# Graph attention layer on one core: queries and residual taken from stored columns of x, in a new order of the loop

### What does this kernel compute?

```python
k = (h @ Wk.T + bk).reshape(n, H, DK)
q = (h @ Wq.T + bq).reshape(n, H, DK)
v = (h @ Wv.T + bv).reshape(n, H, DK)
k = jnp.einsum('nhd,hde->nhe', k, rel_att)
v = jnp.einsum('nhd,hde->nhe', v, rel_msg)
score = jnp.einsum('ehd,ehd->eh', q[dst], k[src]) * rel_pri / sqrt_dk
m = jax.ops.segment_max(score, dst, num_segments=n)
ex = jnp.exp(score - m[dst])
z = jax.ops.segment_sum(ex, dst, num_segments=n)
attn = ex / z[dst]
agg = jax.ops.segment_sum(v[src] * attn[:, :, None], dst, num_segments=n)
t = agg.reshape(n, D_OUT)
trans = t @ Wa.T + ba
alpha = jax.nn.sigmoid(skip)
return trans * alpha + h * (1.0 - alpha)
...
x = _layernorm(x + _L0_gnn_ref(x, src, dst, ...), axis=-1)
```

### What was edited?

The projection makes only keys and values, and also stores the transposed x (x_columns, f32), which it had in any case on chip. In each visit the queries of chunk c+2 are made by PE from 128 stored columns of x (`queries`) and split into three bf16 parts by ACT and DVE. The residual is summed into the output product by PE, from stored columns of x times a diagonal matrix, with the bias as a bf16 product of three rows; ACT copies the sum out (`collect`) and gets the row sum from the same copy, where DVE made the addition before. The order of the `visit` functions of PE, ACT and DVE is new. q_rows and res_rows are gone.

```diff
             def project(t):
...
-                    for kh in range(2):
-                        last = nc.tensor.matmul(bank[6 + t.par][:, j * D:(j + 1) * D],
-                                                xT[:, t.par, (2 * j + kh) * P:(2 * j + kh + 1) * P],
-                                                wq[:, kh], start=(kh == 0), stop=(kh == 1))
...
+            def queries(k):
+                pe.wait_ge(yy_rdy, k.plus(-R3).at())
+                pe.wait_ge(mlT_cp, k.at())
+                pe.wait_ge(xw_in[k.slot], k.landed())
+                pe.nop(nofuse=True)
+                nc.tensor.matmul(WFA, ones_b[0:3, :], bq3[:, :], start=True, stop=False)
+                for kh in range(2):
+                    last = nc.tensor.matmul(WFA, xw[:, k.slot, kh], wq[:, kh], start=False, stop=(kh == 1))
+                last.then_inc(q_mm, 1)
...
             def spread_q(k, q):
...
-                    pe.wait_ge(q_in[k.slot], k.landed())
+                    pe.wait_ge(q_low, k.at())
...
             def finish_mm(p):
...
-                nc.tensor.matmul(WFB, tT[:, 0:P], wa[:, 0], start=True, stop=False)
-                nc.tensor.matmul(WFB, tT[:, P:2 * P], wa[:, 1], start=False, stop=True).then_inc(y_mm, 1)
+                pe.wait_ge(xr_in[p.slot], p.landed(16, 1))
+                pe.nop(nofuse=True)
+                nc.tensor.matmul(WFB, ones_b[0:3, :], ba3[:, :], start=True, stop=False)
+                for kh in range(2):
+                    nc.tensor.matmul(WFB, tT[:, kh * P:(kh + 1) * P], wa[:, kh], start=False, stop=False)
+                for kh in range(2):
+                    last = nc.tensor.matmul(WFB[:, kh * P:(kh + 1) * P], xr[:, p.slot, kh], rdiag[:, :],
+                                            start=False, stop=(kh == 1))
+                last.then_inc(y_mm, 1)
...
             def visit(c, ahead=2):
                 p, n1, n2 = c.plus(-1), c.plus(1), c.plus(2)
+                onehot_unit(c, 0, ahead)
                 tails_T(c)
-                onehot_unit(c, 0, ahead)
+                if ahead >= 1:
+                    spread_q(n1, 3)
+                if ahead >= 2:
+                    codes_T(n2)
                 onehot_unit(c, 1, ahead)
                 if ahead >= 1:
-                    spread_q(n1, 3)
+                    spread_q(n1, 4)
                 carries_T(c)
-                if ahead >= 1:
-                    spread_q(n1, 4)
-                onehot_unit(c, 2, ahead)
-                onehot_unit(c, 3, ahead)
-                if ahead >= 2:
-                    codes_T(n2)
+                if ahead >= 2:
+                    masks_T(n2)
                 if ahead >= 1:
                     spread_q(n1, 5)
+                onehot_unit(c, 2, ahead)
+                finish_T(p, 1 + ahead)
+                onehot_unit(c, 3, ahead)
+                if ahead >= 1:
                     spread_q(n1, 6)
-                if ahead >= 2:
-                    onehotT_unit(n2, 0)
-                    masks_T(n2)
+                finish_mm(p)
                 if ahead >= 1:
                     spread_q(n1, 7)
                 if ahead >= 2:
+                    onehotT_unit(n2, 0)
                     onehotT_unit(n2, 1)
-                finish_T(p, 1 + ahead)
-                if ahead >= 2:
+                    queries(n2)
                     onehotT_unit(n2, 2)
-                    spread_q(n2, 0)
-                finish_mm(p)
                 aggregate(c, 0)
                 if ahead >= 2:
                     onehotT_unit(n2, 3)
                 aggregate(c, 1)
                 aggregate(c, 2)
                 if ahead >= 2:
+                    spread_q(n2, 0)
                     spread_q(n2, 1)
+                aggregate(c, 3)
+                if ahead >= 2:
                     spread_q(n2, 2)
-                aggregate(c, 3)
...
+            def store_columns(t, node):
+                act.wait_ge(x_Tc, t.done(credit=2))
+                act.dma_start(bass.AP(xT_dram.tensor, node, [[NX, P], [P * NX, 2], [1, 2 * P]]),
+                              xT[:, t.par].rearrange("p (a n) -> p a n", a=2)).then_inc(xT_out[t.par], 16)
...
+            def query_high(k):
+                act.wait_ge(q_mm, k.at())
+                act.wait_ge(q_edge, k.plus(-R3).at(NQ))
+                nc.scalar.activation(qs[:, k.slot, 0], WFA, ACT.Copy).then_inc(q_hi, 1)
+
+            def query_middle(k):
+                act.wait_ge(q_rest, k.at())
+                nc.scalar.activation(qs[:, k.slot, 1], q_left[:, :], ACT.Copy).then_inc(q_mid, 1)
+
+            def collect(p):
+                act.wait_ge(y_mm, p.at())
+                act.wait_ge(fin_done, p.plus(-R3).at())
+                act.wait_ge(out_done, p.plus(-R3).at(32))
+                nc.scalar.activation(yy[:, p.slot], WFB, ACT.Copy, accum_out=ln[:, p.slot, 5:6]).then_inc(yy_rdy, 1)
...
-            def residual(p):
-                v.wait_ge(y_mm, p.at())
-                v.wait_ge(xr_in[p.slot], p.landed(16, 1))
-                v.wait_ge(out_done, p.plus(-R3).at(16))
-                v.tensor_tensor(yy[:, p.slot], xr[:, p.slot], WFB, ALU.add).then_inc(yy_rdy, 1)
+            def query_rest(k):
+                v.wait_ge(q_hi, k.at())
+                v.wait_ge(q_low, k.plus(-1).at())
+                v.tensor_tensor(q_left[:, :], WFA, qs[:, k.slot, 0], ALU.subtract).then_inc(q_rest, 1)
+
+            def query_low(k):
+                v.wait_ge(q_mid, k.at())
+                v.wait_ge(q_rest, k.at())
+                v.tensor_tensor(qs[:, k.slot, 2], q_left[:, :], qs[:, k.slot, 1], ALU.subtract).then_inc(q_low, 1)
...
```

More of the change, by code:

```diff
@@ L167, in gnn_program @@
         kvs = on_kv(2, 4748, [P, 2, 2, 2 * D])
-        res = on_kv(2, 6796, [P, 2, 2, D]) if 6796 + 1024 <= SLOT else on_kv(1, 6700, [P, 2, 2, D])
-        assert 2 * T + 3 * SM <= 2700 and 6796 <= SLOT and SM <= 300 and 6700 + 1024 <= SLOT
+        assert 2 * T + 3 * SM <= 2700 and 6796 <= SLOT and SM <= 300
         ident = sb("ident", [P, P])
@@ L219, in gnn_program @@
         mlT = sb("mlT", [H, R3, 2 * P])
-        xr = sb("xr", [P, R3, D])
+        xw = sb("xw", [P, R3, 2, P])
+        xr = sb("xr", [P, R3, 2, P])
+        rdiag = sb("rdiag", [P, P])
+        q_left = sb("q_left", [P, D])
+        ones_b = sb("ones_b", [P, P], BF16)
+        bq3 = sb("bq3", [3, D], BF16)
+        ba3 = sb("ba3", [3, D], BF16)
+        row_pick = sb("row_pick", [P, 3])
+        split = sb("split", [3, 3, D])
+        split_b = sb("split_b", [3, 2, D], BF16)
         qs = sb("qs", [P, R3, 3, D], BF16)
@@ L269, in gnn_program @@
         kv_out = [sem("kv_out0"), sem("kv_out1")]
[L270 to L277, removed]
+        xT_out = [sem("xT_out0"), sem("xT_out1")]
         idx_in = [sem(f"idx_in{b}") for b in range(R3)]
-        q_in = [sem(f"q_in{b}") for b in range(R3)]
+        xw_in = [sem(f"xw_in{b}") for b in range(R3)]
         xr_in = [sem(f"xr_in{b}") for b in range(R3)]
@@ L312, in gnn_program @@
         q_used = event("q_used", NQ)
+        q_mm = event("q_mm")
+        q_hi = event("q_hi")
+        q_rest = event("q_rest")
+        q_mid = event("q_mid")
+        q_low = event("q_low")
         tail_rdy = event("tail_rdy")
@@ L396, in _, with load_edges @@
             sp.wait_ge(pads_in, 256)
[L397 to L402, removed]
+            def load_edges(c, s):
                 first = sp.value_load(base_i[0:1, bass.ds(s, 1)], min_val=0, max_val=EP - RW)
                 second = sp.snap(first + 1)
-                rows = sp.value_load(query_i[0:1, bass.ds(s + 2, 1)], min_val=0, max_val=N * QW)
                 sp.wait_ge(q_used, c.plus(-R3).at(NQ))
@@ L412, in load_chunk, with columns, load_nodes @@
                     .then_inc(idx_in[c.slot], 16)
-                sp.wait_ge(q_edge, c.plus(-R3).at(NQ))
+            def columns(at):
+                return bass.AP(xT_dram.tensor, at, [[NX, P], [P * NX, 2], [1, P]])
+            def load_nodes(c, s):
+                at = sp.value_load(query_i[0:1, bass.ds(s + 2, 1)], min_val=0, max_val=N)
+                sp.wait_ge(q_mm, c.plus(-R3).at())
                 sp.nop(nofuse=True)
-                sp.dma_start(qs[:, c.slot].rearrange("p k d -> p (k d)"), rows1(q_dram, rows)).then_inc(q_in[c.slot], 16)
+                sp.dma_start(xw[:, c.slot], columns(at)).then_inc(xw_in[c.slot], 16)
             def load_residual(c, s):
-                rows = sp.value_load(res_i[0:1, bass.ds(s + 2, 1)], min_val=0, max_val=N * D)
+                at = sp.value_load(query_i[0:1, bass.ds(s + 2, 1)], min_val=0, max_val=N)
                 sp.wait_ge(yy_rdy, c.plus(-R3).at())
                 sp.nop(nofuse=True)
-                sp.dma_start(xr[:, c.slot], rows1(res_dram, rows)).then_inc(xr_in[c.slot], 16)
+                sp.dma_start(xr[:, c.slot], columns(at)).then_inc(xr_in[c.slot], 16)
             def carry_sums(c, s):
@@ L450, in _ @@
             for k in range(R3):
-                load_chunk(Chunk(0, k), k)
+                load_edges(Chunk(0, k), k)
```

(127 more changed lines are left out.)

86 lines of the change are left out of this document (24 added, 62 removed).

### What did one profiled run look like?

One profiled execution on the slowest core, in us unless ns is written; L12 is line 12 of the kernel. 1 busy time (PEld: TensorE's weight loads), 2 busy tenths in 40 slices (PEclk: granted clock), 3 DMA queues, 4 the chain that ended last, 5 costly groups with the idle time before them and its releaser, 6 DMA issues.

```text
span 2326.6 us, 53836 instructions
## 1 busy us (share of the span) xinstructions
PE 2150.2 (92%) x12384; PEld 1480.5 (64%) x12384; DVE 2058.1 (88%) x4715; ACT 1054.8 (45%) x3213; POOL 1544.9 (66%) x1663
## 2 busy tenths in 40 slices
PE   7999959999999999999999999999999999999996
PEld 5666636666666666666666666666666666666665
DVE  7776749999999999999999999999999999999996
ACT  2333334444444444444444444444444444444443
POOL 8000057777777777777777777777777777777772
PEclk9999979999999999999999999999999999999998
DMA  6777768888888888888888888888888888888883
GB/s 192 258 255 261 253 201 247 247 250 247 247 248 249 249 250 250 249 248 248 250 247 247 247 250 248 249 249 249 249 247 250 248 247 248 251 247 249 249 246 112
DMA packets 290564, 565.69 MB, mean 243 GB/s; under 512 B 70358, under 2 KB 176883, under 8 KB 290529
## 3 DMA queue, kind: packets, MB, share of 16 engines
q0 software_dynamic: 126848, 415.04, 60.2%
q1 hardware_dynamic: 122161, 92.62, 12.5%
q10 hardware_dynamic: 41536, 57.82, 7.2%
HBM read 464.81 MB, written 102.24 MB: 244 GB/s over the span
## 4 chain that ended last, share of the span: by engine, by line
POOL 37%; PE 35%; issue 16%; DMA 8%; DVE 3%; POOLq 1%; ACT 0%; DVEq 0%; SPq 0%; ACTq 0%
POOL kv L600 37%; PE bank L761 10%; DMA kv<-kv_rows,src_l 7%; PE bank L657 7%; PE bank L731 5%; PE bank L661 4%; PE bank L778 2%; PE bank L779 2%; PE bank L717 1%; PE bank L771 1%; PE bank L647 1%; PE bank L701 1%; DVE tn L1332 1%; DVE tu L1307 1%; DVE kv L1342 0%
## 5 line engine op out<-in xcount | busy, mean ns | idle before, releaser
L600 POOL DMA_INDIRECT kv<-kv_rows,src_l x1575 | 1497.1, 951 | 737.5 <-issue 464.0
L761 PE MATMUL bank<-kv,onehot 128*128 128x264 f32 x3150 | 785.8, 398 | 4.0 <-DVE kv L1349 0.9
L761 PEld LDWEIGHTS bank<-kv,onehot 128*128 128x128 f32 x3150 | 593.3, 195 | 134.5 <-issue 30.8
L1257 DVE TENSOR_TENSOR prod<-kv,bank 128x512 f32<-128x512 f32 x840 | 530.4, 640 | 146.1 <-DMA kv<-kv_rows,src_l 105.2
L731 PE MATMUL bank<-qs,onehotT 128*128 128x256 bf16 x4725 | 635.9, 277 | 3.1 <-DVE prod L1257 3.1
L731 PEld LDWEIGHTS bank<-qs,onehotT 128*128 128x128 bf16 x4725 | 432.2, 99 | 133.2 <-issue 46.6
L1264 DVE TENSOR_REDUCE score<-prod 128x32 f32<-128x1024 f32 (+1 forms) x420 | 472.6, 1146 | 0.1
L1342 DVE TENSOR_TENSOR kv<-kv,bank 128x1024 f32<-128x1024 f32 (+1 forms) x420 | 472.2, 1146 | 0.3 <-ACT bank L992 0.3
L972 ACT ACTIVATE onehot<-bank 128x512 f32<-128x512 f32 (+1 forms) x420 | 235.4, 561 | 231.9 <-PE bank L701 231.7
L1024 ACT ACTIVATE yy<-yy,ln 128x256 f32<-128x256 f32 x107 | 64.2, 600 | 505.5 <-DVE ln L1374 505.5
L981 ACT ACTIVATE onehotT<-bank 128x512 bf16<-128x512 f32 (+1 forms) x420 | 231.4, 552 | 0.9 <-PE bank L717 0.9
(11 more groups left out here) (211 smaller groups left out, 2121.4 us busy)
## 6 DMA issues: line engine op xcount, KB each, us to landing
kv<-kv_rows,src_l POOLq DMA_INDIRECT x1575, 3.8
kv_rows<-kv ACTq DMA_DIRECT2D x49, 512.0 KB, 2.8
qs<-q_rows SPq DMA_DIRECT2D x105, 192.0 KB
q_rows<-kv ACTq DMA_DIRECT2D x49, 384.0 KB, 3.3
sum_rows<-acc SPq DMA_DIRECT2D x105, 132.0 KB
result<-yy SPq DMA_DIRECT2D x107, 128.0 KB
last_rows<-yy SPq DMA_DIRECT2D x107, 128.0 KB
xr<-res_rows SPq DMA_DIRECT2D x105, 128.0 KB, 3.5
```

The source lines that it names most:

```text
L600: pool.indirect_dma_start(out=kv[:, c.slot, g, 0:2 * D], out_offset=None, in_=kv_dram, in_offset=bass.IndirectOffsetOnAxis(ap=src_l[:, c.s ...
L761: last = nc.tensor.matmul(ps_agg[:, 0:WC], onehot[:, g], kv[:, c.slot, g, D:D + WC], start=(g == 0), stop=(g == G - 1))
L1257: v.tensor_tensor(prod[:, q // 2 % 2, g0 % 4:g0 % 4 + gn], kv[:, k.slot, g0:g0 + gn, 0:D], ps_q[(k.slot * NQ + q) % 3][:, 0:gn * D].rearra ...
```

### How fast was the old version?

| what | value |
|---|---|
| time, median of 3 | 2332.42 us |
| the profiled execution's own time | 2328.48 us |
| its span in the profile | 2326.6 us |
| mean granted clock of TensorE | 0.968 |
| PE busy | 2150.2 us (92%) |
| DVE busy | 2058.1 us (88%) |
| ACT busy | 1054.8 us (45%) |
| POOL busy | 1544.9 us (66%) |
| memory traffic | 565.69 MB, 243 GB/s on average |

### What was predicted before the run?

The prediction took PE and bytes at 243 GB/s to bound the projection, and PE, replacing POOL, the loop: 2332 - 76 + 63 + 3, about 2320 us, leaned to 2310 us for pipeline tails, range 2252 to 2365.

### What happened to the run time?

New time over old: 0.9675, so faster.

The changed kernel took 2255.68 us, the median of 4 runs (2251.74 to 2265.6), against 2333.02 us for the kernel before (4 runs): a ratio of 0.9675, 95% interval 0.9638 to 0.9712. That is about 77 us less.

A forecast was written before the change was run, and what follows sets the result against it.

The forecast's parts named there:

- That PE would replace POOL as the limit of the loop: Loop: PE needs 19.1 us plus some waits, taken as 19.35 us a visit; 105 x 0.6 = 63 us more.
- the forecast's sum (2320): Whole kernel: 2332 - 76 (projection) + 63 (loop) + 3 (set-up and first queries), about 2320 us, leaned down to 2310.
- The other case of the forecast: Loop: PE fits under POOL's 18.75 us a visit, giving 2258 us; no chance of its own stated.
- That PE gains 1.7 us a visit: Loop: a query product, two f32 products half as wide and two short bf16 ones add 1.7 us to PE.
- that its busy time holds tails: PE's busy time holds pipeline tails that packing removes, so the forecast leans from about 2320 to 2310 us.
- That PE limits the projection: Projection: PE nearly full, 192.6 us busy of 210; the query product removed is 2.05 us a tile.
- That a tile would then take 4.2 us: Projection: 1024 KB at 243 GB/s is 4.3 us, so about 4.2 us a tile; 49 x 1.55 = 76 us less.
- 3 us more had been expected: Before the loop: set-up and the first two chunks' queries add 3 us.
- DVE's part in it: Projection: DVE's work on queries and residual goes with the query product; no time given for it.
- That POOL limits the loop before the change: Loop: POOL issues a gather every 1.25 us without a gap, so a visit is 15 x 1.25 = 18.75 us.
- That the order would hide the waits: Loop: the new order starts output rows sooner and should hide most of PE's 0.9 us a visit for tn.
- The slow case of the prediction: Loop: PE packs badly behind the longer query chain PE-ACT-DVE-ACT-DVE; 19.8 us a visit, 2370 us; no chance of its own stated.

### Why was the prediction half right and its size wrong?

The kernel became 77 us faster. The main cause: the query product of the projection on PE is gone. Put back alone into the changed kernel, it brought 90 us back (2345.2 us against 2255.7 us), and a tile of 256 rows took 5.60 us again instead of 3.87. The loop carries the same work, split over the visits (a visit is the work on one chunk of edges), for 13.5 us in all.

- **That PE would replace POOL as the limit of the loop, at 19.35 us a visit (a need of 19.1 us and 0.25 us of waits), for 63 us more in all,** is the step that failed. A visit takes 18.96 us and the loop cost 13.5 us. POOL stayed the limit: in the changed kernel, as before, its 15 gathers a visit follow each other without a gap, none more than 0.32 us after the end of the one before. PE's work just fits under that row. PE was busy 600.0 of 600 us and had no recorded wait; with 0.87 us a visit of its new work left out, it stood idle 29 us of 600, and the kernel took 2263.9 us, no less.
- **The sizes in that step:** 0.25 us a visit was for waits that did not come, 0.14 us for a need of PE put at 19.1 us where 18.96 us was enough, and 0.07 us for a visit of today put at 18.75 us that measures 18.82. That is about 48 us in 105 visits, of the 64 us by which the forecast's sum (2320) missed; the rest lies in the projection and its hand-over. The 0.13 us that a visit did grow is in POOL's own gathers: 31 of 475 were longer than 1.0 us, against 17 of 479 before.
- **The other case of the forecast,** that PE fits under POOL's row, gave 2258 us, and this is what came about, at 2255.7 us. That the number is so near is in part luck: this case left out the 13.5 us of the longer gathers, and the projection with its hand-over gave about 17 us more than it had counted.
- **That PE gains 1.7 us a visit** was about right, and that its busy time holds tails was a good doubt, to which only 10 us were given. In the changed kernel's timeline the query product with its bias takes 1.27 us (1210.04 to 1211.31 us) and the output product with residual and bias 1.62 us (1207.45 to 1209.07). The output product alone took 1.17 us in the kernel before and 0.87 us with only the order changed, each the median of 32 visits. So the new work is 1.7 to 2.0 us, and the old work fits in 17.2 us or less where its busy time had been read as 17.4. How much of that difference is tails, and how much the clock (0.99 in the window read, 1.00 in the changed kernel), no run separates.
- **That PE limits the projection** was right: PE was busy 140 of 140 us (60 to 200 us) both before and after, and 49 x 1.73 = 85 us went.
- **That a tile would then take 4.2 us, for the queues would carry 243 GB/s,** was wrong. A tile takes 3.87 us, PE's own time. With 384 KB a tile stored again, 1408 KB as before, the queues carried 374 GB/s and the kernel took 2252.9 us, the same. A rate seen behind a PE limit is a demand, not a capacity. The forecast also took 5.75 us a tile for today; the timeline says 5.60. Both together made 76 us of 85. A further 5 us came from the shorter hand-over to the first gather, where 3 us more had been expected.
- **DVE's part in it** was named and left out of the sum. With the query product alone taken from the kernel before, the kernel took 2268.6 us against 2328.1: a tile then took about 4.3 us, with DVE busy 128.3 of 140 us on six operations a tile. The first gather came 61.6 us sooner, not 89.9; the rest came only with the other removals of the change.
- **That POOL limits the loop before the change** was right. A gather started every 1.25 us without a wait. The new order alone on the kernel before changed the time by only +0.19% (0.10 to 0.29).
- **That the order would hide the waits** was right, and its weight was not seen. With the loop in the old order and the new work set in late, the kernel took 2598.7 us, 22.2 us a visit. The slow case of the prediction, 19.8 us a visit and 2370 us, named this mechanism and sized it at a fraction.

The Trainium skill, Perfetto Trace Analysis, Identifying the Most-Contended Engine, says that the busy time of matmuls is no good measure of how close TensorE is to its limit, and that the busy share of weight loads is better. This case's traces bear out the first half: matmuls were busy 17.5 us of a visit of 18.82 us before, and 1.7 us or more of new work fitted in for 0.13 us. They do not show the second half: from 900 to 1500 us weight loads were busy 386 us before and 432 us after, 64% and 72%, and at 72% PE already had no idle time.

### What carries over to other kernels?

Work moved from a stage where an engine is full into a loop where another engine sets the pace is nearly free as long as the receiving engine's work, packed without waits, stays under that pace; here 1.7 to 2.0 us a visit cost 0.13 us. Which engine sets the pace is read from the one whose row has no gap and does not shorten when the others are relieved; that a chain of waits names an engine for 97% does not settle it when two engines are without a gap. Before a transfer rate is used as a limit, look whether some engine in that stage was full, since the rate then only follows it. And new links in a software pipeline (product, copy, rest, copy, rest, spread) must be placed with the order of the queues in view: the same instructions took 18.96 us or 22.2 us a visit.

### What did the runs show of the hardware?

- In the projection of the kernel with the added store the queues moved 374 GB/s between memory and the chip over 140 us. The Trainium skill, DMA: Bandwidth & Descriptors, Where 436 GB/s comes from, puts the memory side's limit for one core at about 358 GB/s, half of a stack's 716 GB/s. The measurement, 374 GB/s for a program on one core, lies 4.5% above that, so here the half was no ceiling.
- Short waits of PE may cost twice. In the new order on the kernel before, PE waited 0.55 us and 0.98 us near the end of a visit, and the eight instructions of `aggregate` behind them took 3.42 us, where the same eight took 2.05 us one visit earlier, behind a wait of 0.55 us alone. The rows by window of that kernel:

```profile
1217.00:1223.00 6.00, 4.47 (x21) 2.76 (x18) 5.82 (x9) 1.76 (x4) 4.72 (x5) 0.73 0.86 263
1206.00:1217.00 11.00, 10.88 (x77) 7.38 (x76) 9.88 (x30) 5.18 (x15) 8.31 (x9) 1.00 0.82 240
```

The granted clock is 1.00 (2.4 GHz) in the 11 us in which PE worked nearly without a wait and 0.73 around the waits, a mix of the two levels (1.2 and 2.4 GHz). Waits of this size do not always lower it: with the short products and the residual left out of the changed kernel, PE waited 28.8 us of 600, up to 1.0 us at a time, and the clock stayed at 1.00. The changed kernel's loop, with PE always busy, has 1.00, and the old order with the new work has 0.94. Part of what full packing gives may be the clock; no run separates it.
- The gathers' step of 1.25 us did not follow how busy PE and DVE were, apart from the long ones: it is the same in the loop and at the start of the gathers of the kernel before (312 to 319 us), where PE was busy 3.9 of 7 us and DVE 0.8. The queues' share was about the same in both places (0.83 and 0.85), so its effect is not tested.
